# Passage from attention to feed-forward: tile 3's output projection ahead of tile 1's first layer

## The edit

TensorE's list: tile 1's transposition of its integers moves behind tile 3's last piece of attention; tile 3's output projection comes ahead of tile 2's transposition and of tile 1's first layer. VectorE's list: tile 3's residual and statistics come ahead of tile 0's centring, tile 3's factors ahead of tile 0's maxima, tile 3's integers ahead of tile 1's centring. GpSimd's list: tile 3's normalisation is cut in two around tile 0's inverse deviation, and its integers come ahead of tile 1's inverse deviation. Tile 3's four pieces of the first layer go to the banks bS[0], bS[1], bR[2], bR[3]. Some of the filling products are left out, and the wait for all silus moves to the first tile's second layer.

```diff
--- before.py
+++ after.py
@@ -176,7 +176,9 @@
         bS, bO, bR = bank[0:2], bank[2:4], bank[4:8]
         shifted_octet, score_octet = banks[:, 0:2, :], banks[:, 5:7, :]
         q_bank, k_bank, v_bank = [bR[1], bO[0], bR[3], bR[3]], [bR[2], bO[1], bR[1], bR[1]], [bR[3], bR[2], bR[2], bR[2]]
-        bQ, bH = [bR[3], bR[0], bS[0], bS[1]], [bR[2], bR[3], bR[0], bR[1]]
+        bQ = [bR[3], bR[0], bS[0], bS[1]]
+        hidden_bank = [bR[2], bR[3], bR[0], bR[1]] * (NT - 1) + [bS[0], bS[1], bR[2], bR[3]]
+        hidden_read = [max([0] + [m + 1 for m in range(n) if hidden_bank[m] is hidden_bank[n]]) for n in range(NF * NT)]
         o_bank = [bO[1], bO[1], bR[1], bO[1]]
         NB = 2 + NT
         big_rows, big_all = bS[0], bS[1]
@@ -466,8 +468,8 @@
                             pe.wait_ge(s_r3T, 2)
                         if piece == 3:
                             pe.wait_ge(s_x1, 3)
-                        at_least(pe, s_silu, piece - len(bH) + 1)
-                        dst = bH[piece % len(bH)]
+                        at_least(pe, s_silu, hidden_read[piece])
+                        dst = hidden_bank[piece]
                         pe.matmul(dst[:, :], r3T[32 * n:32 * n + 3, t, :], b1s[32 * n:32 * n + 3, :], start=True,
                                   stop=False)
                         for kc in range(KD):
@@ -494,6 +496,7 @@
                         pe.wait_ge(s_tern, 2 * NW)
                         pe.wait_ge(s_r3T, min(3 + t, NT))
                         at_least(pe, s_out, t - 1)
+                        pe.wait_ge(s_silu, NF * NT)
                     for m in range(8 * half, 8 * half + 8):
                         ins = pe.matmul(bS[t % 2][:, :], zqT[:, m, :], w2T[:, m, :], start=(m == 0),
                                         stop=(m == KF - 1))
@@ -615,37 +618,33 @@
                 shifted(last, 2)
                 weighted_values(last, 1)
                 some(outp, 1)
-                quantised_row(1)
                 shifted(last, 3)
                 weighted_values(last, 2)
                 some(outp, 1)
                 weighted_values(last, 3)
                 tokens_back(last, 0)
                 some(outp, 99)
+                quantised_row(1)
                 some(hidden_first, 1)
                 tokens_back(last, 1)
                 some(hidden_first, 1)
                 attention_transposed(last)
                 some(hidden_first, 99)
-                some(hidden_second, 2)
+                some(out_projection(last), 99)
                 quantised_row(2)
                 some(hidden_second, 99)
-                some(out_projection(last), 99)
-                awake(8, bS[1])
                 some(hidden(2), 99)
                 awake(12, bS[1])
                 quantised_row(3)
                 some(hidden(3), 99)
                 for t in range(NT):
                     if t > 1:
-                        pe.wait_ge(s_silu, NF * NT)
                         awake(16, bR[0])
-                    else:
-                        awake(6, bS[1])
                     hidden_rows(t, 0)
                     hidden_rows(t, 1)
-                    if t > 1:
-                        awake(3, bR[0])
+                    if t == 0:
+                        pe.wait_ge(s_silu, NF * NT)
+                    awake(3, bR[0])
                     ffn_out(t, 0)
                     ffn_out(t, 1)
 
@@ -719,7 +718,7 @@
                     act.wait_ge(s_h, t * NF + n + 1)
                     if n == 0:
                         act.wait_ge(s_tern, t + 2)
-                    act.activation(hid[t][:, 512 * n:512 * n + 512], bH[(NF * t + n) % len(bH)][:, :],
+                    act.activation(hid[t][:, 512 * n:512 * n + 512], hidden_bank[NF * t + n][:, :],
                                    ACT.Silu, scale=lane(f1["dq"], t)).then_inc(s_silu, 1)
 
                 def gelu(t):
@@ -906,7 +905,7 @@
 
                 RS2_STEPS, RMS3_STEPS = 7, 3
 
-                def ffn_norms(t):
+                def row_norms(t):
 
                     step = Steps(pool, s_rs2, RS2_STEPS * t)
                     pool.wait_ge(s_ln2, 2 * t + 2)
@@ -918,9 +917,18 @@
                     pool.wait_ge(s_x1, t + 1)
                     pool.tensor_scalar(x1n[:, :], rows[:, t, :], lane(f1["neg_mu"], t), rstd, ALU.add,
                                        ALU.mult).then_inc(s_x1n, 1)
+
+                def row_rms(t):
+
+                    step = Steps(pool, s_rs2, RS2_STEPS * t + 3)
+                    var, rstd, ms = mv2[:, t, 1:2], lane(f1["rstd"], t), lane(f1["ms"], t)
                     step.then(pool.tensor_tensor(ms, var, rstd, ALU.mult))
                     step.then(pool.tensor_tensor(ms, ms, rstd, ALU.mult))
                     inverse_root(step, lane(f1["rms"], t), ms, 1.0)
+
+                def ffn_norms(t):
+                    row_norms(t)
+                    row_rms(t)
 
                 def row_integers(t):
                     pool.wait_ge(s_q1, 3 * (t + 1))
@@ -1009,10 +1017,11 @@
                 ffn_norms(2)
                 row_integers(2)
                 plus_b2(2)
+                row_norms(3)
                 inverse_deviation(0)
-                ffn_norms(3)
+                row_rms(3)
+                row_integers(3)
                 inverse_deviation(1)
-                row_integers(3)
                 hidden_rms(0)
                 hidden_integers(0)
                 plus_b2(3)
@@ -1362,16 +1371,16 @@
                 dve.tensor_tensor(dq2_row[:, :], inv_sw[:, 1:2], tgate[:, 1:2], ALU.mult)
                 normalise(last)
                 row_factors(2)
+                after_attention(last)
+                ffn_statistics(last)
                 row_integers_out(2)
                 centred(0)
                 normed(0)
-                after_attention(last)
-                ffn_statistics(last)
+                row_factors(last)
                 normed_maxima(0)
+                row_integers_out(last)
                 centred(1)
-                row_factors(last)
                 normed(1)
-                row_integers_out(last)
                 hidden_factors(0)
                 normed_maxima(1)
                 integers_out(0)
```

## The program it belongs to

```python
x = x + tanh(g_xattn) * attention(layernorm(x), ctx, pos)     # 32 heads of 16, rotary positions, Wq, Wkv, Wout, bout
x = x + tanh(g_ffn) * ffn(layernorm(x))

def act_quant(x):       # per row
    scale = 127.0 / clip(max(abs(x), axis=-1), 1e-5)
    return clip(round(x * scale), -128, 127) / scale
def weight_quant(w):    # ternary: -1, 0, 1 times the mean of |w|
    scale = 1.0 / clip(mean(abs(w)), 1e-5)
    return clip(round(w * scale), -1, 1) / scale
def bitlinear158(x, w, b):
    return act_quant(rms_norm(x)) @ weight_quant(w).T + b
def ffn(x):             # 512 -> 2048 -> 512
    h = gelu(silu(bitlinear158(x, w1, b1)))
    h = layer_norm(h, ln_g, ln_b)
    return bitlinear158(h, w2, b2)
```

## The kernel as it stood

| quantity | value |
|---|---|
| time, median of 3 runs | 199.4 us (199.05 to 199.42) |
| the profiled execution's own time | 199.3 us |
| span of its slowest core | 197.5 us (cores: 194.0 to 197.5) |
| busy TensorE products | 163.2 us (83%) |
| busy VectorE | 130.6 us (66%) |
| busy ScalarE | 122.4 us (62%) |
| busy GpSimd | 91.8 us (46%) |
| mean granted TensorE clock of the cores | 0.963 to 0.982 |

### Profiler output for the unedited kernel

The page is one execution under the profiler, slowest core; times in us unless marked ns, Lnnn a source line. Parts: engine busy times, 40 slices in busy tenths (PEclk is TensorE's granted clock), DMA queues, the critical chain, the costliest instruction groups (busy, mean ns, idle before and its releaser), DMA issues.

```text
span 197.5 us, 3562 instructions; the slowest of 8 cores (194.0 to 197.5 us)
## 1 busy us (share of the span) xinstructions
PE 163.2 (83%) x1373; PEld 93.6 (47%) x1373; DVE 130.6 (66%) x244; ACT 122.4 (62%) x143; POOL 91.8 (46%) x120
## 2 busy tenths in 40 slices
PE   0189899897989999796997699999949984958993
PEld 0133357755445554354574344455612544545771
DVE  4893936792569976893598426479894048989521
ACT  2070459289765864867895756999993299806020
POOL 3500870069805857968439706313876033171220
PEclk9999999999999999999999999999975799997999
DMA  6997997999100000000006150000000001010101
GB/s 125 267 311 258 355 295 94 280 337 382 76 0 0 5 0 3 0 0 3 0 3 206 28 196 0 0 0 3 0 2 0 0 0 56 0 53 0 41 15 53
DMA packets 4328, 17.03 MB, mean 86 GB/s; under 512 B 844, under 2 KB 844, under 8 KB 2776
## 3 DMA queue, kind: packets, MB, share of 16 engines
q1 hardware_dynamic: 4168, 16.80, 27.5%
q10 hardware_dynamic: 144, 0.00, 0.0%
HBM read 15.76 MB, written 1.05 MB: 85 GB/s over the span
## 4 chain that ended last, share of the span: by engine, by line
PE 43%; DVE 18%; ACT 13%; POOL 13%; issue 9%; DMA 2%; POOLq 0%; ACTq 0%; DVEq 0%
PE bank L280 14%; DVE neg_max L1068 6%; PE bank L474 5%; PE bank L506 5%; PE bank L498 4%; ACT stage L727 3%; PE bank L345 3%; POOL rope_mem L899 3%; PE bank L358 2%; ACT xn_mem L744 2%; PE bank L471 2%; PE bank L406 2%; DMA posT<-in_pos 2%; POOL f_rms L873 1%; ACT L727 1%
## 5 line engine op out<-in xcount | busy, mean ns | idle before, releaser
L506 PE MATMUL bank<-identf 128*128 128x128 f32 x206 | 26.5, 280 | 0.0
L704 ACT ACTIVATE pv_mem<-bank,e_scale 128x1024 f32<-128x1024 f32 x16 | 17.8, 1115 | 13.2 <-PE bank L386 13.0
L506 PEld LDWEIGHTS bank<-identf 128*128 128x128 f32 x206 | 24.9, 193 | 1.7 <-issue 0.7
L1068 DVE TENSOR_REDUCE neg_max<-bank 128x8 f32<-128x1024 f32 x16 | 19.6, 1222 | 9.3 <-PE bank L358 9.3
L899 POOL TENSOR_TENSOR rope_mem<-rope_mem 128x512 f32<-128x512 f32 x8 | 10.0, 1274 | 21.9 <-DVE rope_mem L1056 21.9
L280 PE MATMUL bank<-Wq_sb,xT 128*128 128x512 f32 x32 | 18.4, 695 | 1.6 <-ACT xT L677 1.6
L474 PE MATMUL bank<-w1T,xqT 128*128 128x512 bf16 x64 | 19.6, 437 | 0.0
L498 PE MATMUL bank<-w2T,zqT_mem 128*128 128x512 bf16 x64 | 16.1, 406 | 3.5 <-ACT zqT_mem L760 3.5
L280 PE MATMUL bank<-Wkv_sb,cT 128*128 128x512 f32 x32 | 16.8, 620 | 0.8 <-DVE neg_max L1068 0.8
L280 PE MATMUL bank<-Wo_sb,aT 128*128 128x512 f32 x32 | 16.8, 620 | 0.0
L722 ACT ACTIVATE stage<-bank,f_dq 128x512 f32<-128x512 f32 x16 | 10.3, 687 | 8.6 <-PE bank L474 8.6
(11 more groups left out here) (198 smaller groups left out, 363.3 us busy)
## 6 DMA issues: line engine op xcount, KB each, us to landing
stage<-in_w1T SPq DMA_DIRECT2D x4, 1024.0 KB, 16.3
stage<-in_w2T SPq DMA_DIRECT2D x3, 1024.0 KB, 28.8
rows<-in_x SPq DMA_DIRECT2D x4, 256.0 KB, 11.5
Wq_sb<-in_Wq SPq DMA_DIRECT2D x1, 1024.0 KB, 9.0
Wkv_sb<-in_Wkv SPq DMA_DIRECT2D x2, 512.0 KB, 11.6
Wo_sb<-in_Wout SPq DMA_DIRECT2D x1, 1024.0 KB, 25.1
w2T<-in_w2T SPq DMA_DIRECT2D x1, 1024.0 KB, 31.7
stage<-in_ln_g SPq DMA_DIRECT2D x1, 1024.0 KB, 5.6
```

What stands on the lines that cost most here:

```text
L506: pe.matmul(where[:, 0:P], identf[:, :], identf[:, :], start=True, stop=True)
L704: act.activation(probs[j % 2], shifted_octet, ACT.Exp, scale=e_scale[:, t:t + 1]).then_inc(s_exp, 1)
L1068: dve.tensor_reduce(neg_max[:, 8 * j:8 * j + 8], score_octet.rearrange("p i (a n) -> p (i a) n", n=P), AX_X, ALU.max, negate=True).then_in ...
```

## On the chip

Run time went down by 2.7%.

The changed kernel took 194.38 us (median of 4 executions, 192.53 to 194.53) against 199.39 us before (199.05 to 199.42): 5.0 us less. The ratio is 0.9733, with a 95% interval of 0.9709 to 0.9757.

A forecast was written before the change was run, and what follows sets the result against it. ScalarE was taken to set the pace until it runs out of work because tile 3's first layer comes late. A gain of 6.2 us less a 0.8 us slip gives 5.4 us: 194.0 us, range 192.3 to 196.5.

The forecast's parts named there:

- The chain to the last silu: Tile 3, residual to silu: first layer starts near 142 us, at full clock; last silu ends about 151, 6.2 us earlier.
- its 5.4 us: Whole kernel: predicted net gain, 6.2 us from tile 3's earlier last silu less 0.8 us of slip.
- The slip of 0.8 us: VectorE converts tile 1's integers before tile 2's residual; attention 3, fourth-piece silu and ScalarE's chain slip some 0.8 us.
- The second layer's chain behind it is the same and moves as a whole: After tile 3's last silu: second layers' chain unchanged, so the sum of 5.4 us carries through.
- the fall of the clock in the second layers: Shorter TensorE fill before second layers: clock falls, products double, later tile 0 chain delays ScalarE; about 200.5 us; slower 0.05.
- The banks: Tile 3's first layer: first pieces need no bank ScalarE must still read; third and fourth follow tile 2's silus from 144.06.

## Looking back

### Why the prediction was right, and which step missed

The prediction was 194.0 us, with a range of 192.3 to 196.5; the measured time is 194.38.

**The main cause.** Before the change TensorE stood 2.64 us ahead of tile 3's first layer of the feed-forward network, the granted clock fell, and the layer took 9.9 us at a mean clock of 0.61 in that stretch, with ScalarE waiting for its pieces. In the changed kernel it runs at 1.00 without a gap between the pieces. With that gap filled in the kernel before, by 12 products whose result nobody reads and with no change of order, the kernel took 194.60 and 194.71 us on one chip and 196.25 us on another, and the median of all core spans went from 196.65 to 192.15 us: 4.5 of the 6.4 us by which the change lowers this median. The other 1.9 us are the rest of the change. On the cores that had the full clock throughout it is 2.25 us: 191.2 us in the filled kernel before, 188.95 us in the changed one. The traces show two parts of it ahead of the second layers. Counted from the same exponential of attention, and against the filled kernel before, the last silu ends 1.77 us earlier, as the first layer starts earlier (143.3 in place of 146.6 us), and the eviction behind it another 0.88 us earlier, as filling products ahead of it are left out. Neither was taken back alone.

**The chain to the last silu** (ScalarE's activation of a piece) held, with a miss that cost nothing. The prediction let the layer start near 142 us, without idle time before it, and the last silu end at 151, 0.8 us later with the slip. The layer started at 143.29, after 0.81 us of idle time, because filling products ran ahead of its transposition until 142; its first silu began at 149.12 all the same, right behind ScalarE's squares, and the last ended at 151.55, 5.65 us earlier than before. The prediction counted on the full clock in this layer, but gave it no share of its 5.4 us; the filling alone shows that most of the gain is the clock. Both lists must change for the full gain: with TensorE's list changed alone the kernel took 197.89 us, with VectorE's and GpSimd's alone 200.34.

**The slip of 0.8 us** was sized wrong. It was put down to tile 1's integers on VectorE ahead of tile 2's residual. That residual came at 117.92 in place of 117.15, but the profiled core of the changed kernel was already 0.35 us late at 107 us (one exponential starts at 107.36 and at 107.01). Counted from this exponential, tile 2's silus begin after 37.39 us in place of 37.05 (144.75 and 144.06), so the slip is 0.34 us. The prediction left out that the same move lets tile 3's last scores go ahead of a transposition for which TensorE had stood 1.61 us.

**"The second layer's chain behind it is the same and moves as a whole"** was wrong. The lead of the changed kernel (slowest core against slowest core) is 5.65 us at the last silu and 6.54 at the first eviction for the second layers, since ScalarE waits 0.21 in place of 1.10 us there; it falls to 4.13 us at tile 1's final sum. On core 0 the granted clock was 0.78 and then 0.59 around tile 1's second layer, which took 6.37 in place of 3.79 us. With 24 filling products in place of 3 ahead of that layer the kernel took 192.12 us, so 2.3 us were lost there. At the last sum the lead is 4.96 us again, because in tile 2's second layer the clock fell in both kernels, and cost more before (5.04 us for products that take 3.63 at full speed; 4.10 in the changed kernel). That the total comes within 0.4 us of 194.0 is these gains and losses nearly cancelling, and so luck in part. The prediction named the fall of the clock in the second layers only as the way to a slower kernel, at 200.5 us; it happened, and cost 2.3 of the 7.3 us that the change wins without it.

**The banks** stood in the prediction as a matter of when a piece may start. With tile 3's first layer put back into the old banks the changed kernel took 197.09 us, 2.7 us more, and with the old banks and a filled gap 194.53 us. So the new banks are worth 2.7 us, nearly all of it by the clock: without them TensorE stands 3.09 us and the layer runs at 0.54.

The Trainium skill, "TensorE: Matmul & The Clock Gate", section "What's actually happening", says that activity releases the throttle and that the hardware looks at a free-running window, so that the point at which the clock changes varies. This case's traces agree that the point varies: in one execution of the changed kernel TensorE stands the same 3.47 us ahead of tile 1's second layer on cores 0 and 4, and then runs at 0.59 on core 0 and at 1.00 on core 4. The reason for it no run here shows.

### What to carry to other kernels

- When a reordering makes a TensorE stage shorter, compare the granted clock of the stage in both traces, and fill the gap ahead of the stage in the old kernel: here that alone gave 4.5 of the 6.4 us by which the median core span fell, with one line of code.
- An operation that two engines hand to each other must move ahead in both lists; moving it in the list of the one that waits (VectorE here) without the one that delivers gave 200.34 us, 0.8 us more than no change at all.
- With several cores, read more than the slowest: the median of the spans and the cores at full clock told the effect of the clock from that of the rest of the change (2.25 us), which the time of the slowest core mixes.

### What the runs showed of the hardware

A fall of the clock moves. With the gap ahead of tile 3's first layer filled in the kernel before, four of eight cores had a fall in tile 1's second layer (4.94 to 5.31 us in place of 3.79), and the kernel took 196.25 us. With the gap ahead of that layer filled too, it ran at full speed on all cores, six of eight had the fall around tile 2's second layer (0.54 on core 1), and the kernel took 196.64 us, no better than with one filling.

GpSimd stretches beside some VectorE work. Timeline of core 0 of the changed kernel:

```profile
129.83 2.34 DVE L1171 SCALAR_TENSOR_TENSOR rope_mem<-stage,f_neg_mu 128x2048 f32<-128x2048 f32 x1
130.04 2.54 POOL L873 TENSOR_TENSOR f_rstd<-f_rstd,neg_half 128x1 f32<-128x1 f32 x1
...
133.81 0.55 POOL L873 TENSOR_TENSOR f_rstd<-f_rstd,neg_half 128x1 f32<-128x1 f32 x1
```

The same power of 128 x 1 elements takes 0.55 us by itself and 2.54 us while VectorE centres a tile; it ends 0.41 us after VectorE does. The new order puts tile 3's deviation, which its first layer needs, beside this operation, and tile 0's inverse deviation waits behind it; VectorE then stands 2.32 us for that one. The Trainium skill, "GPSIMD Engine Reference", section "Specifications", says that GpSimd shares its SBUF interfaces with VectorE and contends with instructions that have two SBUF inputs; VectorE's operation at L1171 has two, and the trace agrees. What these 2 us cost at the end was not tried.
